# Keeping part of the turned slice weights on the chip in the mixer of a four-layer graph network

## What was changed

Three things are changed in the layout of the work. The turned blocks of pairs 0 to 3 (positions 2 to 5 in the order) are copied straight into `first_swT` and are no longer stored or loaded; the other halves of these two groups, which the gather stage stored, are loaded at the mixer's beginning; the remaining twelve blocks take the ring's slots by a table. The tokens pass through DRAM as they lie in memory (128 partitions of 32 tiles), and come back in two parts, of 12 tiles once `XC_USED` is reached and of 20 at `Y_READY`. The reciprocal of `z_e` is cut in two halves, of which the second stands behind `MIX_READY`. The diff:

```diff
--- before.py
+++ after.py
@@ -578,7 +578,7 @@
                 sp.sem_inc(sw_stored[b], 16)
                 sp.sem_inc(swT_stored[b], 16)
 
-            sp.dma_start(natural(core.x_dram), core.x[:, :, :]).then_inc(x_stored, 16)
+            sp.dma_start(core.x_kept, core.x[:, :, :]).then_inc(x_stored, 16)
             core.mixer_weights.load(sp, core.args)
             with sp.Fori(0, pairs // 2) as i:
                 for b in range(2):
@@ -780,13 +780,21 @@
 
 LOAD_AHEAD = 2
 
+BACK_FIRST = 12
+
+
+STAYING = range(2, 6)
+STORE_SLOT = {i: slot for i, slot in zip([k for k in range(PAIRS) if k not in STAYING], (0, 1, 2, 3, 0, 1, 2, 3, 1, 2, 3, 1))}
+STORE_USES = {i: sum(STORE_SLOT[k] == STORE_SLOT[i] for k in STORE_SLOT if k <= i) for i in STORE_SLOT}
+SLOT_USES = [max(STORE_USES[i] for i in STORE_SLOT if STORE_SLOT[i] == slot) for slot in range(SW_RING)]
+
 
 
 (SCALED_TURNED, ST_DONE, DT_DONE, CONV_DONE, Z_DONE, STEPS_SUMMED,
  XC_USED, Y_DONE, Y_TURNED, OT_DONE, BACK_DONE) = range(1, 12)
 (DT_EXPED, DT_LOGGED, CONV_EXPED, Z_EXPED, DECAYED, SQUARED, ROOTED) = range(1, 8)
 (GT_READY, STT_READY, DT_U_READY, DT_P_READY, CONV_READY, STEPS_READY, XC_READY,
- DECAY_READY, Z_INVERTED, MIX_READY, Y_READY, YGT_READY, VAR_READY, OTT_READY) = range(1, 15)
+ DECAY_READY, MIX_READY, Z_INVERTED, Y_READY, YGT_READY, VAR_READY, OTT_READY) = range(1, 15)
 
 
 def mixer(core, st):
@@ -867,22 +875,22 @@
             load(2)
             load(3)
             sp.dma_start(core.coef[:, :], a["L1_gnn_temp"].partition_broadcast(P)).then_inc(core.coef_in, 16)
+            for g in range(2):
+
+                sp.dma_start(core.first_swT[:, 1 - g, 0:4:2, :, :].rearrange("p t k n -> p t (k n)"),
+                             core.swT_dram[4 * g:4 * g + 4:2].rearrange("t p n -> p t n")).then_inc(core.first_in[g], 16)
             for i in range(LOAD_AHEAD):
                 load(i + SW_RING)
             for i in range(PAIRS):
                 if i + SW_RING + LOAD_AHEAD < PAIRS:
                     load(i + SW_RING + LOAD_AHEAD)
+                if i in STAYING:
+                    continue
                 sp.wait_ge(swT_ready, i + 1)
-                sp.dma_start(core.swT_dram[2 * PAIR_ORDER[i] + 1], swT[i % SW_RING]).then_inc(swT_stored[i % SW_RING], 16)
-                if i + SW_RING + LOAD_AHEAD == PAIRS - 1:
-                    for g in range(2):
-                        for c in range(2):
-                            k = PAIR_ORDER.index(2 * g + c)
-                            sp.wait_ge(swT_stored[k % SW_RING], 16 * (k // SW_RING + 1))
-                        sp.dma_start(core.first_swT[:, 1 - g, :, :, :].rearrange("p t k n -> p t (k n)"),
-                                     core.swT_dram[4 * g:4 * g + 4].rearrange("t p n -> p t n")).then_inc(core.first_in[g], 16)
+                slot = STORE_SLOT[i]
+                sp.dma_start(core.swT_dram[2 * PAIR_ORDER[i] + 1], swT[slot]).then_inc(swT_stored[slot], 16)
             for k in range(SW_RING):
-                sp.wait_ge(swT_stored[k], 16 * len(range(k, PAIRS, SW_RING)))
+                sp.wait_ge(swT_stored[k], 16 * SLOT_USES[k])
 
         @block.gpsimd
         def _(pool):
@@ -901,11 +909,13 @@
             pool.dma_start(hy_outT, a["L0_ffn_hy_out_wT"].rearrange("(k p) n -> p k n", p=P)).then_inc(hy_in, 16)
             pool.wait_ge(by_scalar, Z_EXPED)
             nc.gpsimd.tensor_scalar(z_e, z_e, 1.0, None, ALU.add).then_inc(z_plus, 1)
+
+            pool.wait_ge(by_tensor, XC_USED)
+            pool.dma_start(core.x[:, 0:BACK_FIRST, :], core.x_kept[:, 0:BACK_FIRST, :]).then_inc(core.x_back[0], 16)
             pool.wait_ge(by_vector, Z_INVERTED)
             nc.gpsimd.tensor_tensor(z, z, z_e, ALU.mult).then_inc(z_gated, 1)
             pool.wait_ge(by_vector, Y_READY)
-            for k in range(2):
-                pool.dma_start(core.x[:, 16 * k:16 * k + 16, :], natural(core.x_dram)[:, 16 * k:16 * k + 16, :]).then_inc(core.x_back[k], 16)
+            pool.dma_start(core.x[:, BACK_FIRST:NT, :], core.x_kept[:, BACK_FIRST:NT, :]).then_inc(core.x_back[1], 16)
 
         @block.vector
         def _(dve):
@@ -958,7 +968,7 @@
             nc.vector.tensor_tensor(decay, ps[0][:, :].rearrange("p (h t) -> p h t", h=H), bcast_mid(w.a_pos[:, :], G),
                                     ALU.mult).then_inc(by_vector, 1)
             dve.wait_ge(z_plus, 1)
-            nc.vector.reciprocal(z_e, z_e).then_inc(by_vector, 1)
+            nc.vector.reciprocal(z_e[:, 0:DI // 2], z_e[:, 0:DI // 2])
 
             dve.wait_ge(by_tensor, XC_USED)
             nc.vector.tensor_tensor(cb[:, :], ps[1][:, G:2 * G], after[:, :], ALU.mult)
@@ -966,6 +976,7 @@
             own(nc.vector.tensor_tensor(gate[:, :], ps[1][0:G, 2 * G:2 * G + H], w.d_skip[:, :], ALU.add))
             dve.wait_ge(by_scalar, DECAYED)
             nc.vector.tensor_tensor(decay, decay, bcast_row(cb[:, :], H), ALU.mult).then_inc(by_vector, 1)
+            nc.vector.reciprocal(z_e[:, DI // 2:DI], z_e[:, DI // 2:DI]).then_inc(by_vector, 1)
             own(nc.vector.tensor_tensor(heads(y), heads(ps[5][0:G, :]), bcast_mid(gate[:, :], G), ALU.mult))
             dve.wait_ge(by_tensor, Y_DONE)
             own(nc.vector.tensor_tensor(y, y, ps[2][0:G, :], ALU.add))
@@ -985,7 +996,7 @@
             nc.vector.tensor_copy(otT[:, :, :], ps[0][:, 0:4 * G].rearrange("p (k t) -> p k t", k=4)).then_inc(by_vector, 1)
             dve.wait_ge(by_tensor, BACK_DONE)
 
-            dve.wait_ge(swT_stored[0], 16 * PAIRS // SW_RING)
+            dve.wait_ge(swT_stored[0], 16 * SLOT_USES[0])
             own(nc.vector.scalar_tensor_tensor(out=core.way_back, in0=ps[3][:, :].rearrange("p (k f) -> p k f", k=4),
                                                scalar=rstd[:, 0:1], in1=bcast_row(w.out_b8[:, :], 4), op0=ALU.mult, op1=ALU.add))
 
@@ -996,10 +1007,15 @@
             def keep_turned(tiles):
                 nonlocal done
                 for n in range(done, done + tiles):
-                    if n >= SW_RING:
-                        act.wait_ge(swT_stored[n % SW_RING], 16 * (n // SW_RING))
+                    if n in STAYING:
+                        g, c = divmod(PAIR_ORDER[n], 2)
+                        kept = core.first_swT[:, 1 - g, 2 * c + 1, :, :].rearrange("p k n -> p (k n)")
+                    else:
+                        kept = swT[STORE_SLOT[n]]
+                        if STORE_USES[n] > 1:
+                            act.wait_ge(swT_stored[STORE_SLOT[n]], 16 * (STORE_USES[n] - 1))
                     act.wait_ge(turned, n + 1)
-                    nc.scalar.activation(swT[n % SW_RING], turn_ps[:, n % 2, :], ACT.Copy).then_inc(swT_ready, 1)
+                    nc.scalar.activation(kept, turn_ps[:, n % 2, :], ACT.Copy).then_inc(swT_ready, 1)
                 done += tiles
 
             nc.scalar.activation(w.a_pos[:, :], w.a_pos[:, :], ACT.Exp)
@@ -1239,8 +1255,8 @@
 
             def add(g):
                 dve.wait_ge(scattered, g + 1)
-                if g % 4 == 0:
-                    dve.wait_ge(core.x_back[g // 4], 16)
+                if 4 * g in (0, BACK_FIRST):
+                    dve.wait_ge(core.x_back[1 if g else 0], 16)
                 nc.vector.tensor_tensor(xg[:, g, :], out_ps[:, g % 2, :, :].rearrange("p q f -> p (q f)"), xg[:, g, :], ALU.add).then_inc(added, 1)
                 dve.wait_ge(added, g + 1)
                 for t in range(4 * g, 4 * g + 4):
@@ -2178,6 +2194,7 @@
         core.way_back = core.wc[:, :].rearrange("p (k f) -> p k f", k=4)
         core.sw_dram = nc.dram_tensor("sw_scratch", (NT // 2, P, HG), F32, kind="Internal").ap()
         core.swT_dram = nc.dram_tensor("swT_scratch", (NT, P, HG), F32, kind="Internal").ap()
+        core.x_kept = nc.dram_tensor("x_kept", (P, NT, F), F32, kind="Internal").ap()
         core.x_dram = nc.dram_tensor("x_scratch", (N, F), F32, kind="Internal").ap()
         core.rowsum = keep.sb("rowsum", [P, NT])
         core.coef = keep.sb("coef", [P, 5])
```

## What the kernel has to compute

```python
def slice_attention(x):                    # H, P, G = 8, 64, 64; batch 1, N = 4096
    fx = (x @ W_fx.T + b_fx).reshape(B, N, H, P).transpose(0, 2, 1, 3)
    xm = (x @ W_x.T + b_x).reshape(B, N, H, P).transpose(0, 2, 1, 3)
    sw = softmax((xm @ W_slice.T + b_slice) / temp, axis=-1)      # slice weights
    st = einsum('bhnc,bhng->bhgc', fx, sw) / (sw.sum(2) + 1e-05)[..., None]
    ot = hydra(st.transpose(0, 2, 1, 3).reshape(B, G, 512), ...)  # the mixer, 64 slices
    ot = ot.reshape(B, G, H, P).transpose(0, 2, 1, 3)
    out = einsum('bhgc,bhng->bhnc', ot, sw)                       # the scatter
    return out.transpose(0, 2, 1, 3).reshape(B, N, 512) @ out_w.T + out_b

x = x + graph_convolution(layernorm(x), adj, ...)
x = x + slice_attention(layernorm(x))
x = x + graph_attention(layernorm(x), adj, ...)
x = x + routed_mlp(layernorm(x), ...)
```

## The kernel as it stood

| | before |
|---|---|
| median of three runs | 1151.7 us |
| profiled execution, its own time | 1147.1 us |
| span of the profile | 1145.3 us |
| TensorE (PE) busy | 1003.1 us, 88% |
| VectorE (DVE) busy | 779.8 us, 68% |
| ScalarE (ACT) busy | 571.7 us, 50% |
| GpSimd (POOL) busy | 41.0 us, 4% |
| mixer | from 395.8 us, scatter's first product at 445.05 us |

### Its profile

One profiled execution on the slowest core, in us unless ns is written; L12 is line 12 of the kernel. 1 busy time (PEld: TensorE's weight loads), 2 busy tenths in 40 slices (PEclk: granted clock), 3 DMA queues, 4 the chain that ended last, 5 costly groups with the idle time before them and its releaser, 6 DMA issues. The chain is left out here.

```text
span 1145.3 us, 12246 instructions
## 1 busy us (share of the span) xinstructions
PE 1003.1 (88%) x3980; PEld 503.8 (44%) x3980; DVE 779.8 (68%) x1209; ACT 571.7 (50%) x1024; POOL 41.0 (4%) x54
## 2 busy tenths in 40 slices
PE   1878889999589785759999999899999999989997
PEld 1333334444356665623444443334444444445564
DVE  4333444443689662889989899997876689956632
ACT  3444343220599541265555555546655656535564
POOL 0000000000010020100000000000000020010100
PEclk9999999999799897979999999999999999999999
DMA  8999999995352378500000000000000889437885
GB/s 289 419 421 419 419 418 420 419 398 197 89 183 110 138 249 271 184 19 1 1 1 1 1 1 0 1 1 1 0 1 0 300 175 209 118 147 270 307 307 184
DMA packets 80286, 202.85 MB, mean 177 GB/s; under 512 B 7077, under 2 KB 25413, under 8 KB 72038
## 3 DMA queue, kind: packets, MB, share of 16 engines
q1 hardware_dynamic: 73926, 186.28, 43.2%
q0 software_dynamic: 6304, 15.86, 6.2%
HBM read 141.30 MB, written 18.87 MB: 140 GB/s over the span
## 5 line engine op out<-in xcount | busy, mean ns | idle before, releaser
L1745 PE MATMUL late_psum<-att_z,keep_x 128*128 128x512 f32 x1024 | 456.2, 600 | 16.5 <-DVE att_z L1548 11.3
L1522 ACT ACTIVATE att_z<-rows_r_rows,attn_token 128x2048 f32<-128x2048 f32 x127 | 265.8, 2094 | 196.4 <-PE late_psum L1745 196.4
L1548 DVE SCALAR_TENSOR_TENSOR att_z<-att_z,attn_token,masked_mask 128x2048 f32<-128x2048 f32 x127 | 297.1, 2346 | 44.9 <-ACT att_z L1522 43.7
L1745 PEld LDWEIGHTS late_psum<-att_z,keep_x 128*128 128x128 f32 x1024 | 191.7, 191 | 261.6 <-issue 230.4
L426 PE MATMUL gcn_acc<-gcnp_cols,gcnp_y 128*128 128x512 f32 x512 | 230.0, 607 | 42.5 <-DMA gcnp_cols<-in_adjT 22.9
L426 PEld LDWEIGHTS gcn_acc<-gcnp_cols,gcnp_y 128*128 128x128 f32 x512 | 97.3, 194 | 174.5 <-issue 170.4
L344 ACT ACTIVATE gcnp_rows<-gcnp_rows 128x1344 f32<-128x1344 f32 (+7 forms) x56 | 75.8, 1353 | 145.0 <-DMA gcnp_rows<-in_adj 144.5
L388 DVE TENSOR_SCALAR masked_mask<-gcnp_cols 128x2048 uint8<-128x2048 f32 x64 | 77.0, 1222 | 19.6 <-DMA gcnp_cols<-in_adjT 19.6
L1557 DVE TENSOR_SCALAR att_lower<-att_z,attn_token 128x2048 uint8<-128x2048 f32 x64 | 82.2, 1286 | 6.5
L1995 ACT ACTIVATE mlp_hT<-late_psum,masked_mask 128x64 f32<-128x64 f32 x256 | 56.0, 329 | 38.2 <-PE late_psum L2129 37.8
L2040 DVE COPY mlp_rows<-late_psum 128x256 f32<-128x256 f32 x64 | 26.7, 423 | 53.0 <-PE late_psum L2120 52.4
(11 more groups left out here) (321 smaller groups left out, 852.3 us busy)
## 6 DMA issues: line engine op xcount, KB each, us to landing
gcnp_cols<-in_adjT SPq DMA_DIRECT2D x64, 1024.0 KB, 10.5
mlp_picked<-masked_mask SPq DMA_DIRECT2D x62, 512.0 KB, 3.6
masked_mask<-in_L_ffn_WrT SPq DMA_DIRECT2D x2, 4096.0 KB, 19.8
masked_mask<-masked_mask POOLq DMA_DIRECT2D x2, 4096.0 KB, 38.8
gcnp_rows<-in_adj SPq DMA_DIRECT2D x12, 672.0 KB, 8.6
gcnp_rows<-in_adj SPq DMA_DIRECT2D x8, 928.0 KB, 10.0
gcnp_rows<-in_adj SPq DMA_DIRECT2D x8, 800.0 KB, 11.1
scat_swT<-swT_scratch SPq DMA_DIRECT2D x12, 512.0 KB, 4.8
```

What stands on the lines that cost most here:

```text
L1522: nc.scalar.activation(z[:, n % RING, :], core.r_rows[:, half * HALF:(half + 1) * HALF], ACT.Relu, scale=core.token[:, j, LOW:LOW + 1], bi ...
L1548: nc.vector.scalar_tensor_tensor(out=zn, in0=zn, scalar=core.token[:, j, HIGH:HIGH + 1], in1=core.mask[:, j, half * HALF:(half + 1) * HALF ...
L1745: last = nc.tensor.matmul(core.psum[:, ACC_BANKS[p][half][k], :], core.x[:, j, :], z[:, n % RING, k * BANK:(k + 1) * BANK], start=j == 0, ...
```

## Measured

The edit hardly moved the run time (-0.42%).

The changed kernel takes 1146.98 us (median of nine runs, 1144.29 to 1150.18) against 1151.7 us (nine runs, 1147.45 to 1154.6): a ratio of 0.9958, with a 95% interval of 0.994 to 0.9975. It is faster by about 4.7 us, a little over half of the 8.7 us that were forecast.

The account below looks back on a forecast made before the run. The prediction took the queue of transfers, not arithmetic, to bound the mixer's end. About 8 us from the mixer and up to 1 us from TensorE's shorter pause gave 1151.7 - 8.7 = 1143 us, range 1138 to 1148.

Parts of the forecast that it names:

- What set the end before: At the mixer's end: the transfer queue, not arithmetic, sets the end; VectorE's final step waits 10.2 us for a store.
- Which part frees the ring: In the mixer's queue: 1 MB of stores and 1 MB of loads go, 1 MB moves to the beginning, 0.75 MB starts sooner.
- 1.7 us off the chain by the split reciprocal: Around the mixing product: the 3.34 us reciprocal is halved, its second half put behind that product, saving about 1.7 us.
- Arithmetic between y and the way-back product: At the mixer's end: with nothing but arithmetic, VectorE's final step could start at about 431.6 us, 10.8 us sooner.
- The last stores: At the mixer's end: the last store lands at 434 to 436 us, so the mixer ends about 8 us sooner.
- The way that it could turn slower: In the mixer: early 1 MB load delays slice weights, second token part still holds stores; about 1153 us, slower 0.02.
- The shorter pause before the scatter: Between mixer and scatter: TensorE, which idled until the scatter, may return with less of a pause, worth up to 1 us.

## Afterwards

### Why the direction was right and the size nearly twice too large

**What set the end before: right.** The forecast was that full transfer queues, not arithmetic, ended the mixer, because VectorE's last step, which writes `way_back`, waited for a store out of a ring of four buffers. It did: the way-back product, TensorE's last of the mixer, ended 9.05 us before that step. In the changed kernel the gap is 0.05 us, and from 433 to 436 us the transfer engines are 0.08 busy instead of 1.03. That this wait went is the main cause of the 4.7 us by which the kernel became faster (1151.7 to 1146.98 us).

**Which part frees the ring: more than one helps, and they don't add up.** The forecast added up the kept blocks, the moved load and the sooner, longer-rowed token load as if each brought its share. With the blocks kept and the tokens as before, VectorE's last step waited for no store, and the kernel took 0.9911 of the time before (four runs). With all blocks stored and the new token path, the last step still waited for a store, but until 42.49 us after the mixer's first product instead of 46.52, and the kernel took 0.9958, the same as with the whole change. Both of these kernels had the split reciprocal too; either part without it was not tried, nor which piece of the token path frees the slot.

**1.7 us off the chain by the split reciprocal: not by itself.** From the input projection (40 products near the mixer's beginning) to the gated `y` the kernel before took 24.06 us, with the split alone 23.90, with the split and the new token path but all blocks stored 24.04, with the whole change 21.37. What the split saved was lost again in a wait that the trace before already shows: ahead of the product that mixes the slices, TensorE had to turn a block and waited 2.57 us for ScalarE, which had itself waited 2.80 us for a ring slot. With the blocks kept this wait is gone. So the ring held the arithmetic in the middle of the mixer too, and not only its end; the forecast took the arithmetic as free of it. The split alone left the time as it was (0.9996).

**Arithmetic between y and the way-back product: the step that failed.** The forecast held that the arithmetic alone would let VectorE's final step start 10.8 us sooner, and so left the end to the stores; for this it took the products from `y` to the way-back product at their old lengths, 6.5 us in all. They took 15.1 us, and the final step started only 4.5 us sooner (46.52 and 42.05 us after the mixer's first product). This has two terms, of about 4 and 5 us.

- *A wait of 4.08 us.* In TensorE's program the turn of one more block stands ahead of the output product (the 32 products that follow `y`), and the product did not start before it: its input was ready at 424.81 us, the turn began at 428.42, the product at 429.30. That turn needs a PSUM half that ScalarE empties into the ring, and ScalarE waited 4.68 us for the ring slot. So the ring's delay did not vanish but moved from VectorE at the end to TensorE in the middle. With the last turns put behind the way-back product, the output product started 1.04 us after y was ready instead of 5.46. Much of the wait is the change's own doing: GpSimd starts 0.75 MB of token load at 418.69 us, ahead of the store that frees the slot (that of block 9, counting from 0), issued at 420.96. From that store's issue to the copy that waited for it, 6.7 us passed. With this load put off until y was ready it was 4.1 us, and TensorE's wait 1.68 us. The Trainium skill, "DMA: Bandwidth & Descriptors", section "Issuing engines are not separate DMA queues", says that transfers started by different engines share the same 16 engines and interleave; the trace agrees, as the load from GpSimd's queue lengthened the wait for a store from SyncE's by about 2.7 us (6.72 less 4.06). Part of the rest may come from SyncE's order: the block had been copied by 418.38 us, but SyncE issues the load of a later block first, and that load waited for a turn that TensorE ended at 420.56. This was not tested.
- *Half clock, about 4.9 us.* After the wait, in which TensorE was busy 0.35 us of 3, the granted clock fell from 1.00 to 0.50, so from 2.4 to 1.2 GHz. The output product took 6.92 us instead of 3.79, the way-back product 1.97 instead of 1.09, and the two turns beside them 0.9 us more. With spare products run during the same wait the clock stayed at 1.00, the output product took 3.68 us, the mixer (first product to the scatter's first) shrank by 3.97 us, and the kernel took 0.9922 of the time before. The Trainium skill, "TensorE: Matmul & The Clock Gate", section "What's actually happening", says that the array runs at 1.2 GHz when idle and that activity releases it to 2.4; the trace with spare products agrees.

**The last stores: right as a floor, and not reached.** The forecast was that the last block's store would end the mixer, 8 us sooner than before. In the changed kernel the mixer is 5.4 us shorter, and TensorE sets it: the last copy into the ring waited for TensorE's turn (437.18 us), its store landed at about 439.8, and VectorE's last step ended at 439.78 as well. Where spare products kept the clock up the mixer was 9.4 us shorter (49.20 to 39.81; 8.2 counted from the input projection), and there the last store, landed at about 436.1, came after VectorE's last step (ended at 435.38). So the forecast was near what the transfers allow; the size was lost on TensorE. Two readings on the way were off without bearing on the end: the earlier store that the last copy needs was put at about 424 us and was issued at 428.31 (in a profile in which the mixer began 1.1 us later), behind the same ring slot, and the last store before, put at shortly after 443, landed at about 444.1.

**The way that it could turn slower: one part of it came, without cost.** The first groups' early load, 1 MB in the mixer's first microseconds, did slow the slice weights: the six loads issued up to 407 us took 7.4 us in the median, against 2.8 before and 3.4 with all blocks stored, where this load comes late. But TensorE waited for none of them up to there. Its only wait for slice weights in the mixer was 0.94 us at 419.90; the kernel before had none.

**The shorter pause before the scatter: smaller than allowed for.** Up to 1 us was put on TensorE coming back with less of a pause. From the scatter's first product to its first addition it saved 0.6 us (6.04 to 5.45), as the scatter too began at half clock. With spare products, where the clock was 1.00, this stretch took 3.88 us.

One thing outside the mixer can mislead in the two profiles. Their spans differ by only 1.7 us, though the first addition comes 6.0 us sooner counted from the mixer's first product, and 4.6 us counted from the input projection. The profiled execution of the changed kernel began its mixer 1.1 us later, and lost 3.25 us between the first and the last addition, as three groups of the scatter's products took 5.1 to 5.4 us instead of 3.73, against one group before (5.36). With the split reciprocal alone, whose scatter is the same, three groups took that long as well. So this differs between executions and is not put down to the change.

**Open:** why the clock also fell within the output product when the last turns stood behind it (TensorE was busy 2.33 us of the 3 us before), and why it stayed at 0.50 from 424 to 439 us with all blocks stored, though TensorE was busy 2.7 us or more of every 3.

### What to carry to other kernels

When a queue that ends a stage is relieved, follow each engine that feeds it through the order of its program: the wait may come back in front of the work that was about to get sooner. Put optional work, here turning the next block, behind the critical product and not ahead of it, or see that what it waits for is early; and allow for a matmul engine that was made to wait running at half clock when it resumes, as here after 4.08 us. Two measures against the same wait need not add up (here they did not), and a load started earlier can delay a store that something else needs first.

### What was not expected of the hardware

- Eighteen products of zeros, in bf16 and 128x512, kept the granted clock at 1.00 through a wait of 4 us and made the mixer 3.97 us shorter than the change alone (ratios 0.9922 and 0.9958, intervals just overlapping), although they compute nothing.
- Undoing a part of the change did not cost: with the tokens in rows of 512 bytes again, 2 MB loaded late, the mixer was 2.2 us shorter than with the whole change (41.56 against 43.78; 2.5 us counted from the input projection).
- The clock also fell with shorter pauses. With the last turns put off, the longest wait of TensorE from the mixing product to the output product was 0.54 us, and the clock went from 1.00 (424 to 427 us) to 0.56 (427 to 430 us) while it was busy.
